# Six x buffers in the query phase, and the first context batch between the last query projections

### What is the reference?

```python
def attn(query, ctx, mask, Wq, Wk, Wv, Wo):
    Q = (query @ Wq).reshape(b, q_len, G, Hpg, dh) / sqrt(dh)
    K = (ctx @ Wk).reshape(b, kv_len, G, dh)
    V = (ctx @ Wv).reshape(b, kv_len, G, dh)
    scores = einsum('bqghd,bkgd->bghqk', Q, K) + m * rel
    scores = where(mask, scores, neg)
    out = einsum('bghqk,bkgd->bqghd', softmax(scores), V)
    return out.reshape(b, q_len, -1) @ Wo

def ffn(x, w_gate, w_up, w_down, ln_weight):
    h = silu(bit_linear(x, w_gate)) * bit_linear(x, w_up)
    return bit_linear(rms_norm(h, ln_weight), w_down)

x = x + attn(layernorm(x), ctx, mask, Wq, Wk, Wv, Wo)
x = x + ffn(layernorm(x), ...)
```

### What was edited?

The x tiles get six buffers: the three of before, two in a new tile beside the raw weights, one in `o_sb`. The first context batch's transposes, projections and the second one's transposes are placed after the query projections 23 to 30, on all engines; for batch 0 they use banks 4 and 5 instead of 6 and 7. SyncE loads the first query stack and stores and loads the first keys ahead of the last two, or the last, query stores. The broadcast of the bias rows is issued before x tile 3 instead of after it. GpSimd clears `neg_max` before it waits for the query stores; ScalarE alone waits for `probs`.

```diff
+            x_more = raw("x_more", [P, 2, D], F32)
...
+        x_ring = [x_sb[:, n, :] for n in range(3)]
+        x_ring.extend((x_more[:, 0, :], x_more[:, 1, :], o_sb[:].rearrange("p a q -> p (a q)")[:, 0:D]))
...
+        def home(b, n):
+            return banks[:, 4 + n % 2, :] if b == 0 else work(n)
...
+        XR = 6
...
             def load_x(i):
-                after(sp, s["xn_ready"], i - 2)
-                sp.dma_start(x_sb[0:S, i % 3, :], x[i, :, :]).then_inc(s[f"x_in{i % 3}"], 16)
+                after(sp, s["xn_ready"], i - XR + 1)
+                sp.dma_start(x_ring[i % XR][0:S, :], x[i, :, :]).then_inc(s[f"x_in{i % XR}"], 16)
...
-            for i in range(3, LEAD + 4):
+            sp.wait_ge(s["q_add_out"], 16)
+            sp.dma_start(q_d[:, AUG_AT:ROWS, :].rearrange("b a q -> b (a q)"),
...
+            for i in range(3, XR + 2):
                 load_x(i)
...
             for j in range(B):
-                if j + LEAD + 4 < B:
-                    load_x(j + LEAD + 4)
-                if j % QG == 1 and j > QG:
+                if j + XR + 2 < B:
+                    load_x(j + XR + 2)
+                if j % QG == 1 and QG < j < B - QG:
                     store_q(j // QG - 1)
-            store_q(NG - 1)
...
             load_queries(0, 0)
             load_queries(0, 1)
             store_keys(0)
+            store_q(NG - 2)
             load_keys(0, 0)
             load_keys(0, 1)
+            store_q(NG - 1)
             load_ctx(2)
+            sp.wait_ge(s["xn_ready"], B)
...
                 if c < 2 and b == 0:
+                    pe.wait_ge(s["any_ok"], 1)
+                elif c < 2 and b == 1:
                     pe.wait_ge(s["xl_saved"], B)
-                elif c == 0 and b == 1:
-                    pe.wait_ge(s["v_saved"], 2)
-                elif c == 1 and b == 1:
-                    pe.wait_ge(s["kl_saved"], 1)
...
-            for c in range(DB):
-                ctx_transpose(0, c)
-            for c in range(DB):
-                project_k(0, c)
-            for c in range(DB):
-                project_v(0, c)
-            transpose_v(0)
-            for c in range(DB):
-                ctx_transpose(1, c)
+            def lead_in(n):
+                if n == 0:
+                    ctx_transpose(0, 0)
+                    ctx_transpose(0, 1)
+                elif n == 1:
+                    ctx_transpose(0, 2)
+                    ctx_transpose(0, 3)
+                elif n == 2:
+                    for c in range(DB):
+                        project_k(0, c)
+                elif n == 3:
+                    for c in range(DB):
+                        project_v(0, c)
+                elif n == 4:
+                    transpose_v(0)
+                elif n == 6:
+                    ctx_transpose(1, 0)
+                    ctx_transpose(1, 1)
+                elif n == 7:
+                    ctx_transpose(1, 2)
+                    ctx_transpose(1, 3)
+
+            for j in range(B):
+                project_q(j)
+                if j + LEAD < B:
+                    transpose_x(j + LEAD)
+                lead_in(j - B + 9)
             pe.wait_ge(s["ql_saved"], B)
...
+            nc.gpsimd.memset(neg_max[:], 0.0).then_inc(s["pool_init"], 1)
             for par in range(2):
                 pool.wait_ge(s[f"qd_in{par}"], 48 * NG // 2)
-            nc.gpsimd.memset(neg_max[:], 0.0).then_inc(s["pool_init"], 1)
```

More of the change, by code:

```diff
@@ L239, in xattn_ffn @@
             q_add_t q_add_t_ok q_add_out q_add_in
-            x_in0 x_in1 x_in2 stat_ok var_ok rstd_ok xn_ready xt_ready xh_saved xl_saved
+            x_in0 x_in1 x_in2 x_in3 x_in4 x_in5 stat_ok var_ok rstd_ok xn_ready xt_ready xh_saved xl_saved
             q_ready qh_saved ql_saved qd_in0 qd_in1
@@ L332, in store_q @@
                                  ).then_inc(s[f"qd_in{g % 2}"], 16)
-            for i in range(3, LEAD + 4):
-                load_x(i)
[L336 to L340, removed]
+            sp.wait_ge(s["q_add_out"], 16)
+            sp.dma_start(q_d[:, AUG_AT:ROWS, :].rearrange("b a q -> b (a q)"),
+                         q_add_s.rearrange("a h q -> (a h q)").unsqueeze(0)
+                         .broadcast_to([B, (2 + AUG) * GROUPS * QCOL])).then_inc(s["q_add_in"], 16)
+            for i in range(3, XR + 2):
+                load_x(i)
             for j in range(B):
-                if j + LEAD + 4 < B:
-                    load_x(j + LEAD + 4)
-                if j % QG == 1 and j > QG:
+                if j + XR + 2 < B:
+                    load_x(j + XR + 2)
+                if j % QG == 1 and QG < j < B - QG:
                     store_q(j // QG - 1)
-            store_q(NG - 1)
             def load_queries(b, h):
@@ L486, in _ @@
             pe.wait_ge(s["split_lo"], SPLITS)
[L487 to L490, removed]
             def ctx_transpose(b, c):
@@ L510, in ctx_transpose @@
                 for t in range(NT):
-                    last = nc.tensor.transpose(work(c + 1)[:, TILE_AT[t]:TILE_AT[t] + TILE_N[t]],
+                    last = nc.tensor.transpose(home(b, c + 1)[:, TILE_AT[t]:TILE_AT[t] + TILE_N[t]],
                                                ctx_sb[0:TILE_N[t], b % 2, t, c * P:(c + 1) * P],
@@ L517, in project @@
                 for w, src in ((hi, ctx_hi), (hi, ctx_lo), (lo, ctx_hi)):
-                    last = nc.tensor.matmul(work(bank)[:, 0:KP], w[:, c, :], src[:, c, :],
+                    last = nc.tensor.matmul(home(b, bank)[:, 0:KP], w[:, c, :], src[:, c, :],
                                             start=(c == 0 and w is hi and src is ctx_hi),
@@ L544, in transpose_v @@
                 for t in range(NT):
-                    last = nc.tensor.transpose(work(1)[0:TILE_N[t], t * KV:(t + 1) * KV],
+                    last = nc.tensor.transpose(home(b, 1)[0:TILE_N[t], t * KV:(t + 1) * KV],
                                                v_t[:, TILE_AT[t]:TILE_AT[t] + TILE_N[t]], ident[:])
@@ L811, in normal_x @@
                 after(act, s["xt_ready"], i - 1)
-                nc.scalar.activation(xn_sb[0:S, par, :], x_sb[0:S, i % 3, :], ACT.Identity,
+                nc.scalar.activation(xn_sb[0:S, par, :], x_ring[i % XR][0:S, :], ACT.Identity,
                                      bias=neg_mean[0:S, par:par + 1], scale=rstd[0:S, par:par + 1]
@@ L836, in _ @@
                 save_x(i)
[L837 to L842, removed]
             def save_ctx(b, c):
@@ L850, in save_ctx @@
                     after(act, s["v_ready"], b)
-                nc.scalar.copy(ctx_hi[:, c, :], work(c + 1)[:, 0:KP]).then_inc(s["ch_saved"], 1)
+                nc.scalar.copy(ctx_hi[:, c, :], home(b, c + 1)[:, 0:KP]).then_inc(s["ch_saved"], 1)
             def save_keys(b):
@@ L857, in save_keys @@
                 after(act, s[f"k_out{(b - 1) % 2}"], 48 * ((b + 1) // 2))
-                nc.scalar.activation(k_hi[:], work(0)[:, 0:KP], ACT.Copy,
+                nc.scalar.activation(k_hi[:], home(b, 0)[:, 0:KP], ACT.Copy,
                                      scale=any_t[:, b:b + 1]).then_inc(s["kh_saved"], 1)
@@ L865, in save_values_t @@
                 after(act, s["vt_ready"], b)
-                nc.scalar.copy(v_t[:], work(1)[:, 0:KP]).then_inc(s["vt_saved"], 1)
+                nc.scalar.copy(v_t[:], home(b, 1)[:, 0:KP]).then_inc(s["vt_saved"], 1)
             def save_values(b):
@@ L872, in save_values @@
                 after(act, s["pv_done"], NT * (b - 1))
-                nc.scalar.copy(v_sb[:, b % 2, 0:2, :], work(1)[:, 0:2 * KV].rearrange("p (t d) -> p t d", d=KV)
+                nc.scalar.copy(v_sb[:, b % 2, 0:2, :], home(b, 1)[:, 0:2 * KV].rearrange("p (t d) -> p t d", d=KV)
                                ).then_inc(s["v_saved"], 1)
-                nc.scalar.copy(v_sb[0:TILE_N[2], b % 2, 2, :], work(1)[0:TILE_N[2], 2 * KV:NT * KV]
+                nc.scalar.copy(v_sb[0:TILE_N[2], b % 2, 2, :], home(b, 1)[0:TILE_N[2], 2 * KV:NT * KV]
                                ).then_inc(s["v_saved"], 1)
@@ L881, in exponentials @@
                 k = TILE_N[t]
+                if b == 0 and h == 0 and t == 0:
+                    act.wait_ge(s["pool_init"], 4)
                 act.wait_ge(s["st_ready"], exps_before(b, h, t + 1))
@@ L922, in slot, with lead_in @@
                 exponentials(b, 0, 0)
[L924 to L931, removed]
+            def lead_in(n):
+                if n == 0:
+                    save_ctx(0, 0)
+                    save_ctx(0, 1)
+                elif n == 1:
+                    save_ctx(0, 2)
+                    save_ctx(0, 3)
+                elif n == 2:
+                    save_keys(0)
+                elif n == 3:
+                    save_values_t(0)
+                elif n == 4:
+                    save_values(0)
+                elif n == 6:
+                    save_ctx(1, 0)
+                    save_ctx(1, 1)
+                elif n == 7:
+                    save_ctx(1, 2)
+            for j in range(B):
```

(36 more changed lines are left out.)

### What does the profiler show before the change?

The page is one execution under the profiler, slowest core; times in us unless marked ns, Lnnn a source line. Parts: engine busy times, 40 slices in busy tenths (PEclk is TensorE's granted clock), DMA queues, the critical chain, the costliest instruction groups (busy, mean ns, idle before and its releaser), DMA issues.

```text
span 1122.4 us, 17898 instructions
## 1 busy us (share of the span) xinstructions
PE 996.9 (89%) x6001; PEld 685.3 (61%) x6038; DVE 849.1 (76%) x1396; ACT 742.6 (66%) x1292; POOL 527.3 (47%) x635
## 2 busy tenths in 40 slices
PE   2654987879999999999999999758999999999997
PEld 2542987767667777677776777324555555555553
DVE  3547655357888888888888888657999999999996
ACT  3656544347777777777776776626777777777775
POOL 0003222014554445544455544446777666666763
PEclk9656998989999999999999999868999999999999
DMA  8922466865555555555555554310111111111100
GB/s 315 272 88 74 160 230 238 289 205 166 172 159 166 171 171 166 162 169 165 178 159 171 169 160 119 79 65 11 38 39 38 38 38 39 38 38 39 39 29 29
DMA packets 75865, 142.82 MB, mean 127 GB/s; under 512 B 7486, under 2 KB 34878, under 8 KB 75614
## 3 DMA queue, kind: packets, MB, share of 16 engines
q1 hardware_dynamic: 75774, 141.68, 39.9%
HBM read 95.12 MB, written 47.55 MB: 127 GB/s over the span
## 4 chain that ended last, share of the span: by engine, by line
PE 74%; DMA 6%; issue 5%; DVE 5%; SPq 4%; ACT 4%; POOL 2%; POOLq 0%; ACTq 0%; DVEq 0%
PE banks L690 15%; PE banks L518 10%; PE banks L557 9%; PE banks L733 7%; PE banks L594 7%; PE banks L581 6%; PE banks L673 6%; PE banks L511 4%; DMA x_sb<-in_x_dram 4%; PE banks L606 2%; PE banks L478 2%; PE banks L724 2%; PE banks L545 1%; ACT v_t L866 1%; PE banks L436 1%
## 5 line engine op out<-in xcount | busy, mean ns | idle before, releaser
L1302 DVE TENSOR_REDUCE neg_max<-banks 100x2 f32<-100x724 f32 x256 | 234.0, 914 | 102.7 <-PE banks L557 99.5
L1058 POOL TENSOR_TENSOR psum<-probs 128x800 f32<-128x800 f32 x64 | 122.5, 1915 | 260.3 <-PE banks L606 229.6
L885 ACT ACTIVATE probs<-banks 128x800 f32<-128x800 f32 (+1 forms) x192 | 161.5, 841 | 72.9 <-PE banks L581 72.2
L1108 POOL TENSOR_TENSOR hw_sb<-h_sb,lnw_sb 128x512 f32<-128x512 f32 x100 | 141.4, 1436 | 42.1 <-DVE h_sb L1411 42.1
L557 PE MATMUL banks<-k_st,q_st 105*100 105x362 f32 x512 | 141.2, 357 | 9.5 <-DVE neg_max L1302 4.9
L1062 POOL TENSOR_TENSOR psum<-psum,probs 128x800 f32<-128x800 f32 x64 | 121.2, 1894 | 10.8 <-ACT probs L885 2.2
L557 PEld LDWEIGHTS banks<-k_st,q_st 105*100 105x100 f32 x512 | 73.1, 167 | 60.1 <-DVE neg_max L1302 32.2
L581 PE MATMUL banks<-q_st,k_st 105*128 105x400 f32 (+1 forms) x384 | 102.7, 349 | 3.9 <-ACT probs L885 3.9
L1311 DVE RECIPROCAL rden<-banks 128x100 f32<-128x100 f32 x128 | 97.9, 770 | 9.3 <-PE banks L606 9.3
L690 PE MATMUL banks<-gate_t,xq_t 128*128 128x512 bf16 x387 | 95.2, 384 | 2.4 <-ACT xq_t L963 1.8
L690 PE MATMUL banks<-up_t,xq_t 128*128 128x512 bf16 x389 | 96.6, 381 | 0.6
(11 more groups left out here) (153 smaller groups left out, 2231.2 us busy)
## 6 DMA issues: line engine op xcount, KB each, us to landing
q_st<-q_scratch SPq DMA_DIRECT2D x64, 328.1 KB, 3.3
k_st<-k_scratch SPq DMA_DIRECT2D x64, 297.0 KB, 3.6
ctx_sb<-in_ctx_dram SPq DMA_DIRECT2D x64, 256.0 KB, 2.9
q_scratch<-q_hi SPq DMA_DIRECT2D x16, 800.0 KB, 5.5
k_scratch<-k_hi SPq DMA_DIRECT2D x64, 181.0 KB, 2.8
ctx_sb<-in_ctx_dram SPq DMA_DIRECT2D x32, 210.0 KB, 3.5
x_sb<-in_x_dram SPq DMA_DIRECT2D x32, 200.0 KB
q_scratch<-q_lo SPq DMA_DIRECT2D x8, 800.0 KB, 8.6
```

The lines of the kernel that those rows point to most:

```text
L885: nc.scalar.activation(probs[0:k, t, 2 * h * QCOL:2 * (h + 1) * QCOL].rearrange("p (g q) -> p g q", g=2), st_bank[0:k, :, 0:QCOL], ACT.Exp ...
L1058: nc.gpsimd.tensor_tensor(psum2[0:TILE_N[0], part], probs[0:TILE_N[0], 0, part], probs[0:TILE_N[0], 1, part], ALU.add).then_inc(s["psum_ha ...
L1108: nc.gpsimd.tensor_tensor(hw_sb[:, part], h_sb[:, i % 2, part], lnw_sb[:, part], ALU.mult).then_inc(s["f_hw"], 1)
L1302: nc.vector.tensor_reduce(neg_max[0:S, h, :, SHIFT_AT + r], sq_bank[0:S, :, 0:KP], AX_X, ALU.max, negate=True).then_inc(s["max_done"], 1)
```

### How long did it take before?

| | |
|---|---|
| median of 3 runs | 1123.33 us (1121.52 to 1124.31) |
| the profiled execution | 1124.21 us, its span 1122.4 us |
| TensorE (PE) busy | 996.9 us, 89% of the span |
| VectorE (DVE) busy | 849.1 us, 76% |
| ScalarE (ACT) busy | 742.6 us, 66% |
| GpSimd (POOL) busy | 527.3 us, 47% |
| mean granted TensorE clock | 0.948 of full speed |
| q_st loads, x64 | 328.1 KB each, 3.3 us from issue to landing |
| x_sb loads, x32 | 200 KB each |

### Did it help?

New time over old: 0.9869, so faster.

The changed kernel takes 1108.39 us (median of 4 runs, 1104.59 to 1112.70) against 1123.50 us before, also the median of 4 runs: a ratio of 0.9869, with a 95% interval of 0.9826 to 0.9913. The profiled execution took 1104.59 us, its span 1102.8 us; it is the fastest of the four.

The account below looks back on a forecast made before the run. It took x loads, not TensorE, to bound the query phase: 110 + 81.5 + 6 + 7.5 = 205 for the last projection, first slot at 205.5 lasting 19.5, slot 1 at 225 instead of 245. Forecast 1104 us, range 1096 to 1114.

Parts of the forecast that it names:

- its two gains: Query phase: fewer waits for x tiles with six buffers; behind it: the exposed 18.3 us to the first scores go under the projections.
- The x tiles, not TensorE, bound the query phase: Query phase: x loads wait about 8.3 us per four projections; TensorE needs 81.5 us of the 99.4 us taken.
- three tiles that are there early free 2.5 more: Start of the query phase: three more x tiles are already loaded, so it begins 2.5 us earlier, at 110.
- its two terms: Query phase without the moved context work: 81.5 us of TensorE work plus 6 us of remaining stalls.
- A store no longer stands behind a load that waits for its buffer: Query phase: six buffers let x loads be asked for several projections earlier, so query stores are not held up; no separate size.
- The x load still queues behind a group's stores; 6 us of stalls stay: Query phase: a store lands 8.6 us after issue, close to a group's 10 us of TensorE, so 6 us of stalls are left.
- The exposed 18.3 us behind the last projection go, at a price of 7.5 us in the loop and 4.6 us in slot 0: Context transposes, key projection, key store and load go under the projections; 7.5 us more TensorE work, slot 0 19.5 instead of 14.9.
- Slot 0 grows because the last query store stands ahead of the third context load and the next keys: First slot: the exponentials need that store landed; the slot takes 19.5 us instead of 14.9.
- The strongest way to slower: Query phase and first slot: 7.5 us on top, first slot past 30 us, kernel 1128 us; slower by over 0.3%: 0.03.
- the 20 us forecast: Start of slot 1: at 225 us instead of 245, with what follows shifted unchanged.

### Why was the prediction right, and where its sum was off?

The main cause is the six x buffers, with the issue order that goes with them. With them alone the kernel took 1107.5 us against 1121.6 (ratio 0.9875, 0.9846 to 0.9903); the whole change measured 0.9869 (0.9826 to 0.9913) and, in a second set of runs, 0.9902 (0.9870 to 0.9934). With the context work moved alone, the ratio was 1.0000 (0.9982 to 1.0018). Direction and range of the forecast were right; one of its two gains was not there. Below, the loop is the stretch from the first to the last query projection, the weight copies are ScalarE's copies of the query weight just ahead of it, and a slot is told by VectorE's first maximum in it.

- *The x tiles, not TensorE, bound the query phase, and more buffers free some 12 us of the loop; three tiles that are there early free 2.5 more.* Right, and the sum nearly to the number: the loop was forecast at 87.5 us without the context work, and took 87.0 with the buffers alone (99.4 before). But its two terms were both off and cancelled, which is luck: TensorE was busy 84.5 us instead of the 81.5 forecast, and idle 2.6 instead of 6. Of the 12.4 us saved, 9.2 were idle time of TensorE; the other 3.2 were busy time, which fell from 87.7 to 84.5 us for the same count of matmuls while the mean granted clock of the loop rose from 0.93 to 0.97. The first projection came 1.9 us earlier (16.9 us behind the weight copies instead of 18.8); whether by the early tiles or by the broadcast of the bias rows, now ahead of them, was not separated. Together slot 3 came 14.2 us earlier.

- *A store no longer stands behind a load that waits for its buffer.* Right: before, ScalarE's copies of the projections waited 14.8 us in four waits for query stores to land, and with the six buffers not at all.

- *The x load still queues behind a group's stores; 6 us of stalls stay.* The first half is right, the stalls were put too high. The waits for x are still 7.1 to 7.9 us long in the chain, about 11.5 us apart instead of 14.0, but they run beside projections: TensorE waited 1.8 us for x tiles in the whole loop with the buffers alone, instead of 11.1. The Trainium skill, page "DMA: Bandwidth & Descriptors", section "Two DMAs through the same engine are not ordered", says that the descriptors of one queue of a DMA engine start in order. The trace is in line with that: a 200 KB tile issued right behind 2.4 MB of stores landed after 7.6 to 7.8 us, and one with no query store ahead of it after 3.3 us (at 107.47 us in the kernel before).

- *The exposed 18.3 us behind the last projection go, at a price of 7.5 us in the loop and 4.6 us in slot 0.* This step failed: it left 5.7 us of gain, and there was none. The chain did go; the price was too low in three places. Against the six buffers alone (means of the two traces of the changed kernel), the distance from the last projection to the first maximum fell by 17.6 us, as forecast. The loop took 9.4 us more instead of 7.5, slot 0 took 6.1 more instead of 4.6 (20.7 us instead of 14.6), and slots 1 and 2, forecast unchanged, together 1.9 more (31.8 instead of 29.9). That leaves about 0. With six buffers TensorE is busy 84.5 of the loop's 87.1 us, so work moved into it is not hidden: it was busy 92.6 us with the moved work, 8.1 more, and waited about 1 us more.

- *Slot 0 grows because the last query store stands ahead of the third context load and the next keys.* Right as a mechanism: with that store cut to 1/32 in the changed kernel, slot 0 fell from 20.5 and 20.9 to 16.6 us. But it does not explain the missing gain. The same cut in the kernel with six buffers alone brought slot 3 3.2 us earlier as well, by a faster way of the first keys (their store landed in 3.0 us instead of 6.0), and left the moved work worth 1.5 us. The store had a cost in the old order too, inside the 18.3 us that the forecast counted as won.

- *The strongest way to slower: the 14 us rhythm stays and the context work comes on top.* With the context work moved alone just that happened: the x waits began at 129.9, 143.9 and 158.9 us, and the last projection came 11.2 us later, counted from the weight copies. The shorter way behind it gave most of that back: slot 3 came 2.9 us later, in one trace, and the time of the kernel was the same within 0.2%.

Some of the agreement is luck. In the profiled execution slot 1 starts 18.9 us earlier than before, close to the 20 us forecast, but 2.0 us of it lie ahead of the query phase, where the weight copies happened to begin earlier; counted from them it starts 16.6 us earlier, and 15.9 in the second trace. The forecast of 1104 us matches the fastest of the changed kernel's eight runs (1104.6); the others lie up to 1113, and the second set of runs saved 11.2 us.

What stays open: the 3.4 us that slots 0 to 2 take longer even with the store cut (part of it a wait of 2.7 us for the next keys), how much of it the low granted clock makes, and the spread of the changed kernel's runs.

### What carries over to other kernels?

Look at whether a wait on the chain is long only because its load is asked for too late, behind a store of known length. Enough buffers to ask before that store cure it: here TensorE then ran 84.5 of 87.1 us. Moving an exposed chain into a loop pays only as far as that loop has idle time on the engine that is moved to, and only if no engine meets the same wait ahead of the moved piece in its own program: with three buffers the loop had 11.8 us of idle time, and the moved work filled none of it, since VectorE stood waiting for an x tile ahead of the moved piece. Where traffic piles up behind a phase, price it on both sides: what it delays in its new place, and what it delayed in the old.

### What did the runs show of the hardware?

Issuing the same DMAs took SyncE longer behind more traffic. In the changed kernel six context loads, issued right behind the last query store of 2.4 MB, took 5.83 us of issue together; with that store cut to 75 KB they took 3.84. Three such loads, issued at 224.28 us of the changed kernel behind three loads of 0.9 MB together, took 1.34. That the traffic ahead is the reason is inferred from these times; the next keys' store, behind them in SyncE's program, was held up by them. SyncE's timeline of the changed kernel:

```profile
205.97 0.93 SPq L337 DMA_DIRECT2D q_scratch<-q_hi  x2
206.95 1.12 SPq L337 DMA_DIRECT2D q_scratch<-q_lo  x1
208.11 5.83 SPq L290 DMA_DIRECT2D ctx_sb<-in_ctx_dram  x6
...
224.28 1.34 SPq L290 DMA_DIRECT2D ctx_sb<-in_ctx_dram  x3
```

and with the cut store:

```profile
219.22 3.84 SPq L290 DMA_DIRECT2D ctx_sb<-in_ctx_dram  x6
```

TensorE's granted clock fell behind the wait in slot 0, and stayed low into slot 1. In the changed kernel (bounds, us, then PE, PEld, DVE, ACT and POOL busy with instructions, granted clock, DMA share, GB/s):

```profile
205.00:214.00 9.00, 7.00 (x36) 5.53 (x36) 6.09 (x8) 2.54 (x7) 0.00 (x0) 1.00 0.85 280
214.00:218.00 4.00, 0.69 (x4) 0.69 (x5) 0.00 (x0) 0.48 (x2) 1.43 (x1) 0.77 1.04 351
218.00:226.00 8.00, 5.67 (x22) 4.19 (x20) 4.50 (x7) 3.12 (x7) 0.00 (x0) 0.50 0.65 200
226.00:230.00 4.00, 3.89 (x14) 3.76 (x15) 0.92 (x1) 1.87 (x5) 1.28 (x1) 0.53 0.90 279
```

TensorE was busy 0.69 of 4 us at 214 to 218 while the DMA engines were busy throughout at 351 GB/s, and the 8 us behind that ran at the lower of its two levels (0.50, 1.2 GHz). What the clock alone cost was not measured apart.
